# Layer norm of a six-layer attention stack: epsilon, application and next bias on GpSimd behind VectorE's aggregation

### What does this kernel compute?

```python
def _layernorm(x, axis=-1, eps=1e-05):
    m = jnp.mean(x, axis=axis, keepdims=True)
    v = jnp.var(x, axis=axis, keepdims=True)
    return (x - m) / jnp.sqrt(v + eps)
...
    x = _layernorm(x + _L0_attn_ref(x, ...), axis=-1)     # linear attention, causal   (LIN)
    x = _layernorm(x + _L0_xattn_ref(x, ctx_1024, ...))   # cross attention            (X0)
    x = _layernorm(x + _L0_ffn_ref(x, ...), axis=-1)      # sign weights, clipped      (FFN0)
    x = _layernorm(x + _L1_attn_ref(x, ...), axis=-1)     # softmax self attention     (SELF)
    x = _layernorm(x + _L1_xattn_ref(x, ctx_1024, ...))   # cross attention            (X1)
    x = _layernorm(x + _L1_ffn_ref(x, ...), axis=-1)      # weights from frequencies   (FFN1)
```

### What does the change do?

VectorE ends its part of a norm with `bn_aggr`. GpSimd then adds epsilon, from a small constant tile as a tensor operand, raises to the power, applies mean and factor in four instructions, and adds the next bias. Within GpSimd each step waits for the one before by semaphore. The planner's estimate of `ln` changes from 1.0 us on VectorE to 1.6 us on GpSimd, so `STEPS` is planned anew.

```diff
     if kind == "ln":
-        return [("dve", 1.)] + ([("pool", 1.2)] if layer in BIAS_AFTER else []), 0
+        return [("pool", 1.6)] + ([("pool", 1.2)] if layer in BIAS_AFTER else []), 0
...
         if kind == "y":
-            out += [(f"var{s}", step), (f"rstd{s}", step)]
+            out += [(f"var{s}", step), (f"eps{s}", step), (f"rstd{s}", step)]
...
-        out = [(f"x{s}", step)]
+        out = [(f"x{s}", step), (f"ln_begun{s}", step)]
...
-    return sum({"split": 1, "norm": 1, "y": 4 if x[2:] == (FFN0,) else 2}.get(x[0], 0) for x in STEPS)
+    return sum({"split": 1, "norm": 1, "y": 3 if x[2:] == (FFN0,) else 1}.get(x[0], 0) for x in STEPS)
...
+        eps_ln = sb("eps_ln", [P, TT])
...
         @block.gpsimd
...
                     if kind == "y":
                         done(pool, it, f"var{s}", step)
+                        nc.gpsimd.tensor_tensor(VE[s][:, :], MV[s][:, :, 1], eps_ln[:, :], ALU.add)\
+                          .then_inc(sems[f"eps{s}"], 1)
+                        done(pool, it, f"eps{s}", step)
                         nc.gpsimd.tensor_tensor(RST[s][:, :], VE[s][:, :], halves[:, :], ALU.pow)\
                           .then_inc(sems[f"rstd{s}"], 1)
                     if kind == "ln":
-
                         layer = step[2]
+                        done(pool, it, f"rstd{s}", ("y", s, layer))
+                        pool.sem_inc(sems[f"ln_begun{s}"], 1)
+                        for tt in range(TT):
+                            ins = nc.gpsimd.tensor_scalar(X[s][:, tt, :], Z[s][:, tt, :], MV[s][:, tt, 0:1],
+                                                          RST[s][:, tt:tt + 1], ALU.subtract, ALU.mult)
+                        ins.then_inc(sems[f"x{s}"], 1)
                         if layer in BIAS_AFTER:
                             done(pool, it, f"x{s}", step)
                             nc.gpsimd.tensor_tensor(XB[s][:, :, :], X[s][:, :, :],
...
         @block.vector
...
                         for tt in range(TT):
                             ins = nc.vector.bn_aggr(MV[s][:, tt, :], ST6[s][:, tt, :])
-                        link(ins)
-                        nc.vector.tensor_scalar(VE[s][:, :], MV[s][:, :, 1], EPS_LN, None, ALU.add)\
-                          .then_inc(sems[f"var{s}"], 1)
-                    if kind == "ln":
-                        done(dve, it, f"rstd{s}", ("y", s, step[2]))
-                        for tt in range(TT):
-                            ins = nc.vector.tensor_scalar(X[s][:, tt, :], Z[s][:, tt, :], MV[s][:, tt, 0:1],
-                                                          RST[s][:, tt:tt + 1], ALU.subtract, ALU.mult)
-                        ins.then_inc(sems[f"x{s}"], 1)
+                        ins.then_inc(sems[f"var{s}"], 1)
```

More of the change, by code:

```diff
@@ L651, in build @@
         NW = 16
-        N_GPREP = 2 + 2 * NS + 1 + 1
+        N_GPREP = 3 + 2 * NS + 1 + 1
         N_VZERO = 1 + 2 * NS
@@ L713, in _ @@
         def _(pool):
-            for ap, v in [(zeros[:, :], 0.0), (VT[0][:, :, :], 0.0), (VT[1][:, :, :], 0.0), (halves[:, :], -0.5),
+            for ap, v in [(zeros[:, :], 0.0), (VT[0][:, :, :], 0.0), (VT[1][:, :, :], 0.0), (halves[:, :], -0.5), (eps_ln[:, :], EPS_LN),
                           (VA[0][:, :, :], 0.0), (VA[1][:, :, :], 0.0), (KM[0][0:ROWS, :, :, :].bitcast(F32), 0.0)]:
@@ L723, in _ @@
             last.then_inc(prep_gpsimd, 1)
+            for name in ("x0", "x1"):
+                pool.sem_inc(sems[name], 1)
             with pool.Fori(0, PAIRS) as it:
@@ L837, in _ @@
         def _(dve):
-            for name in ("dve_freed", "masked", "x0", "x1"):
+            for name in ("dve_freed", "masked"):
                 dve.sem_inc(sems[name], 1)
```

### Where does the old version spend its time?

One profiled execution on the slowest core, in us unless ns is written; L12 is line 12 of the kernel. 1 busy time (PEld: TensorE's weight loads), 2 busy tenths in 40 slices (PEclk: granted clock), 3 DMA queues, 4 the chain that ended last, 5 costly groups with the idle time before them and its releaser, 6 DMA issues.

```text
span 797.2 us, 12528 instructions
## 1 busy us (share of the span) xinstructions
PE 674.7 (85%) x3644; PEld 384.8 (48%) x3644; DVE 534.7 (67%) x1396; ACT 326.1 (41%) x426; POOL 66.0 (8%) x67
## 2 busy tenths in 40 slices
PE   2439999996999999998635699999879999999982
PEld 1225775453545455545323367555435455545442
DVE  6433588676797887768516247777588879867763
ACT  0110014553256666754313001454415656586350
POOL 6000011001000001011110001110100000010111
PEclk9755899999599999999857569999968999999995
DMA  6655000001103000000013610000030110000000
GB/s 176 133 131 106 11 12 21 1 1 46 21 1 67 1 9 13 13 10 1 14 51 93 132 40 22 21 1 1 5 62 1 36 31 1 21 1 22 0 1 27
DMA packets 23638, 27.09 MB, mean 34 GB/s; under 512 B 3728, under 2 KB 15504, under 8 KB 23312
## 3 DMA queue, kind: packets, MB, share of 16 engines
q1 hardware_dynamic: 18768, 23.82, 13.3%
q10 hardware_dynamic: 4800, 2.41, 1.1%
HBM read 15.52 MB, written 8.60 MB: 30 GB/s over the span
## 4 chain that ended last, share of the span: by engine, by line
PE 62%; issue 15%; DVE 8%; DMA 7%; SPq 3%; ACT 2%; POOL 2%; DVEq 0%; ACTq 0%; POOLq 0%
PE BANK L1148 9%; PE OTP L1181 8%; PE SC L1167 8%; PE SC L1112 5%; PE BANK L1074 4%; PE BANK L1150 4%; PE OTP L1134 3%; DVE NEG L978 3%; PE OTP L1130 3%; PE BANK L1157 2%; PE OTP L1212 2%; PE OTP L1208 2%; DMA QD<-SM 2%; PE BANK L1232 2%; PE BANK L1099 2%
## 5 line engine op out<-in xcount | busy, mean ns | idle before, releaser
L978 DVE TENSOR_REDUCE NEG<-BANK 128x2 f32<-128x308 f32 (+1 forms) x512 | 264.3, 577 | 45.3 <-PE BANK L1148 24.9
L809 ACT ACTIVATE PR<-SC 128x1024 f32<-128x1024 f32 x128 | 125.2, 1022 | 63.3 <-PE SC L1167 62.5
L1148 PE MATMUL BANK<-KM,QS 96*128 96x512 f32 x256 | 106.4, 486 | 8.7 <-DMA KM<-KD 6.0
L1167 PE MATMUL SC<-QS,KM 128*128 128x512 f32 x256 | 84.6, 421 | 0.0
L1150 PE MATMUL BANK<-KM,QS 96*128 96x308 f32 x256 | 75.7, 356 | 9.1 <-DVE QS L908 3.8
L1148 PEld LDWEIGHTS BANK<-KM,QS 96*128 96x128 f32 x256 | 49.3, 207 | 70.7 <-DVE NEG L978 51.5
L819 ACT ACTIVATE PR<-SC 128x1024 f32<-128x1024 f32 x64 | 62.4, 1022 | 28.7 <-PE SC L1195 28.7
L1150 PEld LDWEIGHTS BANK<-KM,QS 96*128 96x128 f32 x256 | 44.8, 188 | 49.3 <-DVE NEG L978 19.6
L1181 PE MATMUL OTP<-PR,VA 128*32 128x512 f32 x512 | 67.9, 605 | 0.0
L965 DVE TENSOR_TENSOR PR<-SC,C 128x512 f32<-128x512 f32 x64 | 40.5, 685 | 39.1 <-PE SC L1112 39.0
L1112 PE MATMUL SC<-QS,KM 96*128 96x128 f32 x256 | 43.0, 333 | 19.0 <-DMA QS<-QD 19.0
(11 more groups left out here) (116 smaller groups left out, 823.6 us busy)
## 6 DMA issues: line engine op xcount, KB each, us to landing
KM<-KD SPq DMA_DIRECT2D x96, 64.0 KB
QS<-QD SPq DMA_DIRECT2D x12, 256.0 KB, 3.9
KM<-PR SPq DMA_DIRECT2D x8, 256.0 KB, 5.4
KD<-Z SPq DMA_DIRECT2D x8, 256.0 KB, 2.0
KD<-O SPq DMA_DIRECT2D x8, 256.0 KB, 2.3
QD<-SM SPq DMA_DIRECT2D x8, 256.0 KB, 5.0
KM<-KD SPq DMA_DIRECT2D x96, 19.2 KB
X<-in_x_dram ACTq DMA_DIRECT2D x4, 256.0 KB, 4.1
```

Of the source, the lines that this page charges most:

```text
L809: nc.scalar.activation(PR[:, unit % 2, 2 * half:2 * half + 2, :], SC[place][:, :, :], ACT.Exp, scale=SCALE).then_inc(sems["probs"], 1)
L978: nc.vector.tensor_reduce(dst, src, AX.X, ALU.max, negate=True).then_inc(sems["dve_freed"], 1)
L1148: ins = mm(bank[:, :], q, KM[s][0:ROWS, g, j, :], start=True, stop=True)
L1167: ins = mm(SC[place][:, a, :], KM[s][:, g, 2 * half + a, kt * P:kt * P + P], QS[s][:, g, :], start=True, stop=True)
```

### How long did it take before?

| | before |
|---|---|
| median of 3 runs, us | 798.18 |
| lowest and highest, us | 794.99, 800.58 |
| span of the profiled execution, us | 797.2 |
| mean granted TensorE clock in it | 0.887 |
| TensorE busy, us | 674.7 (85%) |
| VectorE busy, us | 534.7 (67%) |
| ScalarE busy, us | 326.1 (41%) |
| GpSimd busy, us | 66.0 (8%) |
| mean HBM traffic, GB/s | 30 |

### What happened to the run time?

New time over old: 1.0387, so slower.

The kernel after takes 828.59 us (median of 4 runs, 827.12 to 830.57) against 797.65 us for the kernel before in the same comparison. The ratio is 1.0387, with a 95% interval of 1.0355 to 1.0419: 31 us slower. The profiled execution took 828.2 us with a span of 826.4 us, at a mean granted TensorE clock of 0.888, which is that of before (0.887). The equal means do not take the clock out of the difference: TensorE is busy 682.4 us for 674.7 with the same 3644 matmuls, and the granted clock of single stretches differs (experiments 1 and 2).

What follows compares the result with a forecast made beforehand. TensorE was taken to bound mid-iteration and the serial layer norm the iteration's end; about +4.5 us for exposed norms and -4.5 us for VectorE's relief sum near zero, giving 798 us, range 785 to 812.

Steps and rivals of the forecast that it cites:

- The limits: Mid-iteration TensorE is the limit (busy 98.17 of 100 us); at an iteration's end the layer norm is a serial link.
- The number of exposed norms: VectorE's 11.3 us of waits are ten of 1.13, so some ten of 24 norms are exposed: about +4.5 us.
- The application on GpSimd: Applying mean and factor in each norm takes 1.6 us on GpSimd against 1.11 on VectorE.
- The handovers: Within each norm, one handover less between engines; with it the exposed norm is about 0.45 us longer.
- The relief of VectorE: 14 hidden norms free VectorE of 18 us in all; TensorE being the limit there, a quarter credited: -4.5 us.
- The order: All steps planned anew with new durations: several us either way, setting the range's width, not in the sum.
- The rival named in the prediction: GpSimd's four applications take 3 us, exposed norms cost 19 us against 4.5 relief: about 813 us; slower by over 1%: 0.30.

Runs made afterwards that it cites:

- experiments 1 and 2: First: kernel before with only the planner's norm estimate changed, so new order: 816.23 us. Second: kernel after with that estimate put back, so old order: 822.08 us.

### Why was the prediction wrong?

**The main cause.** The change costs 31 us (ratio 1.0387) through two things. The larger is that a norm whose end TensorE waits for became 2.30 us longer, 4.79 us for 2.49, because GpSimd applies mean and factor in 3.13 us where VectorE took 1.11. With the operations moved and the old order of steps kept, the kernel took 822.1 us, ratio 1.0297. The other is the new order that the planner makes from the changed estimate: with that order alone, every operation on its old engine, the kernel took 816.2 us, ratio 1.0215. The two do not add in full: together they give 3.9%, not 5.1%.

**The limits: right.** The prediction said that TensorE is the limit in the middle of an iteration and that a norm is a serial link at its end. Both show. From the sixth to the seventh of an iteration's 12 norms TensorE was busy 84.3 of 85.2 us before, and the stretch was 85.0 us with VectorE's share of the norm taken away in the old order. At the end of an iteration the step between the last two norms grew from 8.42 to 10.70 us, by just the one longer norm in it.

**The number of exposed norms: right in size.** The prediction took ten, from VectorE's ten waits of 1.13 us for GpSimd. In the kernel before TensorE's transpositions waited for ten applications. With application and epsilon on GpSimd in the old order, ten of the stretches that begin with a norm grew by over 1 us, and shortening every application by 1.57 us gave back 15 us there and 17 us in the new order, as much as 9.5 and 11 norms in full. The longer norm is exposed more often, though partly: in the kernel after TensorE waited for 16 applications, and 14 stand in the chain of work that ended last.

**The application on GpSimd: the step that failed most.** The prediction estimated 1.6 us for four tiles, from the 1.27 us of an addition over 512 columns and 0.1 us for each further instruction, for which it had no row. It took 3.13 us, 798 ns a tile. Measured alone, behind the loop and with VectorE idle, the same instruction took 0.80 us, an addition of the same 128 columns 0.45 us, and the same form over 512 columns 2.08 us. So a tensor_scalar with two tile scalars and two operations costs 0.37 us plus 3.3 ns a column, where the prediction put in 0.1 us and the addition's rate. With half the application, which makes it 1.57 us, the kernel in the old order took 805.4 us for 822.1. The forecast put 0.45 us on each of ten norms; a norm that is exposed in full became 2.30 us longer, and ten of them make 23 us in place of 4.5.

The Trainium skill's page "GPSIMD Engine Reference", section "4.1 Engine selection", says of elementwise work on GpSimd that "1-input is roughly line-rate". This case does not agree for this form: 798 ns against VectorE's 341 ns on the same tile. The same section's advice, to give elementwise work to VectorE, the runs bear out: taking it to GpSimd cost 3.0% in the unchanged order.

**The handovers: wrong in sign.** The prediction expected one handover less to save about 0.05 us. With the application cut to 1.57 us, the length that it had assumed, the norm was 0.73 us longer than before, and 0.27 us of that lie outside the application. The application began 0.21 us behind the power on its own engine, where VectorE had begun 0.04 us behind it, and the power began 0.36 us behind the end of the aggregation, for 0.28 before. That is about 3 us over ten norms.

**The relief of VectorE: wrong in the old order, in part real in the new.** A quarter of the 18 us freed was credited, 4.5 us. In the old order, in the stretch bounded by TensorE, the 1.2 us that VectorE lost brought 0.2 us. Over the whole kernel in the old order the cost, 2.97% or 24 us, is that of ten norms 2.30 us longer, 23 us; nothing of a credit is seen in it. In the new order there is some relief: the same stretch went from 86.5 us with everything on its old engine to 85.4 us with the operations on GpSimd, in both iterations and at full granted clock. There, too, half the application took 811.4 us, less than the 816.2 us of that order with everything on its old engine, although an exposed norm was longer. The rest of that difference was not separated; the granted clock differs in some of the stretches.

**The order: left out of the sum.** The prediction took the new plan as a spread of several us either way. Alone it moved the time by 17 us, more than the 14 us from the forecast to the top of the range. In the new plan 23 steps stand behind the last norm of an iteration's first element, where 10 stood, with nothing but the store of that element left to fill the gaps: the second element's next norm came 22.8 and 22.3 us after it in the two iterations, instead of 10.9 and 11.4. TensorE was also busy 684.5 us for 674.7 with the same 3644 matmuls, some of them in stretches at a lower granted clock; its share of the 17 us was not separated. Given the moved operations the order costs less, 828.6 us for 822.1. A part of this lies behind the end of the first element, where the same 65 matmuls took 12.7 us at a granted clock of 0.91 in the kernel after and 14.8 us at 0.82 with the order alone. That the planner had too short an estimate was not the trouble: with 3.4 us in place of 1.6 it gave 832.7 us.

**The rival named in the prediction.** It was that four applications take 3 us, and they took 3.13. It put the time at 813 us; the operations alone made it 822, because it still held the credit for VectorE and left out the gaps between GpSimd's own instructions, and the order took it to 828.6.

What stays open: the stretch from the last norm of the first iteration to the first norm of the second is 92.3 us for 88.0, while the order alone gives 88.7 and the operations alone 89.6. About 2 us there belong to the two together, and their cause is not shown.

### What carries over to other kernels?

Before work goes to an idle engine, its price there has to come from the same form of instruction: the same kind of operands, number of operations and columns. A row of another form on that engine was wrong by a factor of two here. An engine with room is no reason when the work is a link of a serial chain, and freeing an engine that the stage does not wait for gives little: 0.2 us of 85 here in one order, 1.1 us in another. Where a planner reads the changed number, build the new order and the new operations apart, for an order by itself moved this kernel by 2%. And an equal mean clock does not mean that the clock had no part: compare it stretch by stretch.

### What did the runs show of the hardware?

A GpSimd tensor_scalar over 128x128 took 0.80 us with two tile scalars and two operations, 0.64 us with two constants, and 0.60 us with one tile scalar and one operation; a power over only 128x4 took 1.02 us, an addition over 128x4 0.20 us. So constants in place of tile scalars save 0.16 us an instruction, and on a small operand the operation decides the price.

Where GpSimd's extra instructions ran at the same time as VectorE's four applications, both were slower: the four took 1.28 us in place of 1.11, and the GpSimd instruction 0.89 us in place of 0.80. This is the timeline of the run with added GpSimd instructions:

```profile
789.43 1.28 DVE L1046 TENSOR_SCALAR X<-Z,MV,RST 128x128 f32<-128x128 f32 x4 [1.13 <-POOL RST L738]
789.48 0.89 POOL L751 TENSOR_SCALAR XB<-Z,halves 128x128 f32<-128x128 f32 x1
```

In the kernel after the applications on GpSimd took 794 to 806 ns throughout, so GpSimd was not slowed there. On VectorE the 48 casts to NMP took 197 ns on average for 175 before, 1.1 us in all; that GpSimd's work beside them is the cause is likely, but not shown.
